# Four GNN layers on eight cores: the calls of four engines put in another order

## The chip, the cores and the metric

The kernel runs on the 8 cores of one Trainium2 chip. The cores work on their own graphs and exchange nothing. The time of a run is the device time of the slowest core in microseconds (us). Before the change the median of 3 runs is 151.75 us (151.1 to 152.67).

## The reference, cut to what matters

There are 32 graphs of 256 nodes with 128 features, and a weighted adjacency of 256 x 256 for each; a core has four graphs. Four layers follow each other, each with a residual and each behind `relu(layernorm(x))`:

```python
h = relu(layernorm(x)); x = x + L0(h, adj)   # elu(gate * D^-1/2 A D^-1/2 h theta + (1 - gate) * h W_h)
h = relu(layernorm(x)); x = x + L1(h, adj)   # softplus(xn W_self + (I - S_out A S_in) xn W_neigh)
h = relu(layernorm(x)); x = x + L2(h, adj)   # silu(rmsnorm((A h + eps h) W1 + b1)) W2 + b2
h = relu(layernorm(x)); x = x + L3(h, adj)   # graph attention, 8 heads
# L3: logits = q_i + k_j + (1 - adj) * -1e9; attn = softmax(leaky_relu(logits)); out = attn @ heads
#     result = sigmoid(concat(out) @ fp_w + fp_b + h)
```

## The kernel before

**Tiles.** A graph is two blocks of 128 nodes on the partitions. Everything of the four graphs stays in SBUF; the kernel reads its inputs once and writes 128 KB for each graph at the end. All arithmetic is in 32-bit floats but for the score products. PSUM's eight banks are two for scores (`ps_s`), one for turned weights and preparations (`ps_t`), one in which attention sums up (`ps_o`), and four (`ps_x`) for the graphs; graph 0 works in the score banks in the first three layers, and graphs 2 and 3 have one bank each.

**Engines and orders.** Every task is a small function on one engine, with the graph `p` as argument (attention also has a unit `u` of two heads, and a half, block or piece). It waits for its inputs on semaphores, works, and raises its own. Each engine's program is a written list of such calls, run strictly in order: 204 tasks on ScalarE behind its DMA issues, 186 on VectorE, 206 on TensorE, 48 on GpSimd. So a task starts when its engine has done all calls before it in the list and its semaphores are there. A wait in one call holds everything behind it in that engine's list. Nothing decides an order at run time.

**Start.** SyncE issues the loads of x and of the adjacency for graphs 0 to 3, then seven small rows for `short_rows`, then `w_neigh` and the large weights (lines 266 to 290). ScalarE issues the weights of the first layer (`load_weights`, line 465). `adj_transpose(p)` (L1431) turns the adjacency as soon as it is in, `adj_evac(p)` (L489) copies it with its column sums, `transpose0` and `relu_ht0` give the normed features, `project(p, r)` multiplies them with three weights (it waits for `w_proj`), `project_out(p, r)` copies it, and `hop0(p)` multiplies the adjacency with it. It needs all of these. `keep_warm(n)` is n products of the identity that nobody reads, fillers for TensorE's clock; each is two matmul instructions. `prep_short()` (L1386) turns the small rows and waits for all seven.

**Layers 0 to 2.** VectorE and ScalarE take turns over the graphs: gate, elu, statistics, normed rows, softplus, hidden layer. GpSimd takes the share that its functions name: `normed_rows` (L375), `gate_mix` (L383, L385), `residual0` and `residual1` (L389, L394), `add_epsilon` (L355), `x_plus_b2` (L362), `mask(p)` (L369: the adjacency made into the additive mask that the first row minimum of graph p waits for), `prep_w1` (L347), `prep_zero` (L332, L336: fills), `features_bias(p)` (L400, L402: first summand of the end result).

**Attention.** For each of 16 units: TensorE's `scores(p, u, i)` for both blocks; VectorE's `row_minimum` (L1125, adds the mask and finds the minimum) twice and `leaky` (L1138); ScalarE's four `exp` (L612); VectorE's `reciprocal` (L1144); GpSimd's `normalise` (L411, four instructions; VectorE does the last two units); TensorE's `turn_weights` (L1601) twice, each followed by a copy, `et_evac` (L623); TensorE's `attend` twice (L1617). The scores lie in a ring of four buffers `S`, the turned weights in two buffers `ET`. `head_features(p, k)` and `g_evac(p, k)` prepare the eight heads' features, which the first `attend` of graph p needs. At the end come `final_in`, `final_sigmoid`, `final_out` and the store.

## Time and profile before

| | us |
|---|---|
| median of 3 runs | 151.75 (151.1 to 152.67) |
| the profiled execution's own time | 153.23 |
| its span, slowest core (6) | 151.4 |
| spans of the eight cores | 146.8 to 151.4 |
| TensorE, VectorE, ScalarE, GpSimd busy on core 6 | 131.0, 118.0, 118.7, 72.8 |

The span runs from a core's first instruction to its last; 1.8 us of the execution's time lie around it. The profile is one execution and is 1.5 us longer than the median run. The page is of core 6. Times in timelines are from the start of that core's span. A task can be several instructions; matmuls of one task overlap, so the busy time of TensorE is not its time at its peak.

### The profile page before, as it was taken

The numbers are of one execution on the slowest core, as the hardware profiler recorded it, in microseconds if no ns is written. First come the engines' busy times: TensorE is split into PE (matmuls) and PEld (weight loads), VectorE is DVE, ScalarE is ACT, GpSimd is POOL, SyncE is SP. The second block draws the span as 40 slices with busy tenths as digits, with TensorE's granted clock in tenths as the row PEclk, the third lists the DMA queues.
The fourth block names the chain that finished last, engine by engine and source line by source line (L and its number), as shares of the span: only waits on it lengthen the run. The fifth ranks groups of instructions, "written<-read, shape, count | busy, mean of one in ns | idle before, by whom it ended". The sixth has DMA issues, their size and how long they took to land.

```text
span 151.4 us, 3074 instructions; the slowest of 8 cores (146.8 to 151.4 us)
## 1 busy us (share of the span) xinstructions
PE 131.0 (87%) x913; PEld 115.1 (76%) x921; DVE 118.0 (78%) x501; ACT 118.7 (78%) x344; POOL 72.8 (48%) x122
## 2 busy tenths in 40 slices
PE   5839995997969899879999979899999997997990
PEld 5739774787857778658698969797998886887990
DVE  2068299999998998789999968778975995974832
ACT  1734897997758995698989969979799997896731
POOL 2010632008863733891041396948419999892000
PEclk9975899999999999999999999999999999999999
DMA  4698920000000000000000000000000000000003
GB/s 133 136 286 174 242 56 2 4 0 0 0 0 4 2 0 0 3 2 6 0 0 5 4 0 0 1 7 0 3 0 2 6 0 0 0 4 0 9 26 104
DMA packets 6669, 4.63 MB, mean 31 GB/s; under 512 B 649, under 2 KB 6270, under 8 KB 6654
## 3 DMA queue, kind: packets, MB, share of 16 engines
q1 hardware_dynamic: 6076, 4.19, 10.9%
q10 hardware_dynamic: 578, 0.26, 0.7%
q8 instruction: 7, 0.11, 0.4%
q14 instruction: 8, 0.07, 0.1%
HBM read 3.88 MB, written 0.52 MB: 29 GB/s over the span
## 4 chain that ended last, share of the span: by engine, by line
DVE 25%; PE 25%; POOL 24%; ACT 9%; issue 8%; DMA 5%; SPq 1%; POOLq 0%; DVEq 0%; ACTq 0%
POOL S L411 14%; PE ps_o L1617 8%; DMA A<-adj_dram 5%; POOL xn L375 5%; PE ps_x L1365 4%; PE ps_t L1601 3%; DVE st L935 3%; PE ps_s L1365 3%; ACT S L612 2%; DVE xn L946 2%; POOL ZH L400 2%; POOL ZH L402 2%; DVE S L1138 2%; PE ps_o L1365 2%; DVE G L1075 2%
## 5 line engine op out<-in xcount | busy, mean ns | idle before, releaser
L411 POOL TENSOR_SCALAR S<-S,rc 128x256 f32<-128x256 f32 x56 | 31.8, 585 | 20.9 <-DVE rc L1144 20.8
L1617 PE MATMUL ps_o<-G,ET 128*128 128x128 f32 x256 | 33.6, 277 | 0.1
L612 ACT ACTIVATE S<-S,nm 128x256 f32<-128x256 f32 x64 | 31.8, 503 | 0.7 <-DVE S L1138 0.7
L1617 PEld LDWEIGHTS ps_o<-G,ET 128*128 128x128 f32 x256 | 31.4, 192 | 1.1 <-issue 0.6
L1125 DVE CUSTOM_DVE_ANT_0 S<-ps_s,A 128x256 f32<-128x256 f32 x64 | 23.9, 419 | 3.6 <-issue 3.5
L1138 DVE SCALAR_TENSOR_TENSOR S<-S 128x1024 f32<-128x1024 f32 x16 | 20.3, 1268 | 0.0
L623 ACT ACTIVATE ET<-ps_t 128x512 f32<-128x512 f32 x20 | 11.8, 591 | 6.6 <-PE ps_o L1617 4.9
L1601 PE MATMUL ps_t<-ident,S 128*128 128x128 f32 x80 | 12.4, 277 | 2.7 <-POOL S L411 2.5
L1365 PE MATMUL ps_o<-ident 128*128 128x128 f32 x62 | 12.3, 349 | 1.7 <-POOL ident L326 1.7
L1601 PEld LDWEIGHTS ps_t<-ident,S 128*128 128x128 f32 x80 | 9.2, 141 | 4.9 <-POOL S L411 3.9
L1365 PEld LDWEIGHTS ps_o<-ident 128*128 128x128 f32 x62 | 11.2, 262 | 1.7 <-POOL ident L326 1.7
L612 ACT ACTIVATION_READ_ACCUMULATOR S<-S,nm 128x1 f32 x64 | 12.5, 195 | 0.0
L1365 PE MATMUL ps_s<-key_rows,qk_cols 128*128 128x512 bf16 x24 | 9.0, 382 | 1.1 <-DMA key_rows<-qk_cols 0.9
L474 ACT ACT_TABLE_LOAD x4 | 5.1, 1283 | 3.2 <-issue 3.2
L1601 PE MATMUL ps_x<-ident,S 128*128 128x128 f32 x48 | 7.2, 273 | 0.1
L580 ACT ACTIVATE G<-ps_x 128x512 f32<-128x512 f32 x12 | 7.1, 590 | 0.0
L369 POOL TENSOR_SCALAR A<-A 128x512 f32<-128x512 f32 x4 | 2.5, 618 | 9.5 <-ACT AT L489 9.3
L1365 PE MATMUL ps_x<-y,AT 128*128 128x128 f32 x48 | 6.5, 279 | 0.4 <-ACT het_gate L604 0.3
L503 ACT ACTIVATE lv<-mv,ln_guard 128x2 f32<-128x2 f32 x12 | 3.5, 290 | 4.0 <-DVE mv L940 4.0
L383 POOL TENSOR_TENSOR mix<-mix,het_gate 128x256 f32<-128x256 f32 x2 | 1.5, 726 | 10.7 <-DVE mix L982 10.6
L1365 PEld LDWEIGHTS ps_x<-y,AT 128*128 128x128 f32 x48 | 5.9, 191 | 0.9 <-ACT y L602 0.8
L935 DVE BATCH_NORM_STATS2 st<-x_in 128x6 f32<-128x128 f32 x8 | 1.9, 278 | 6.0 <-DMA x_in<-x_dram 6.0
(261 smaller groups left out, 365.8 us busy)
## 6 DMA issues: line engine op xcount, KB each, us to landing
A<-adj_dram SPq DMA_DIRECT2D x4, 256.0 KB, 7.9
x_in<-x_dram SPq DMA_DIRECT2D x4, 128.0 KB, 7.3
w_sb<-L_gnn_W_dram SPq DMA_DIRECT2D x2, 256.0 KB, 6.0
G<-L_gnn_fc_w_dram SPq DMA_DIRECT2D x1, 512.0 KB, 7.8
G<-L_gnn_fp_w_dram SPq DMA_DIRECT2D x1, 512.0 KB, 8.9
out_dram<-x_in SPq DMA_DIRECT2D x4, 128.0 KB, 2.0
rmsw_rows<-L_gnn_rms_weight_dram SPq DMA_DIRECT2D x1, 256.0 KB, 7.8
key_rows<-qk_cols SPq DMA_DIRECT2D x12, 4.0 KB
```

The costliest lines, as they stand in the source:

```text
L375: last = pool.tensor_scalar(xn[p][:, r, :], src[:, r, :], mv[p][:, r, 0:1], rs[p][:, r:r + 1], ALU.subtract, ALU.mult)
L411: last = pool.tensor_scalar(weights, weights, rc[n % RING][:, k:k + 1], 1.0, ALU.mult, ALU.mult)
L474: act.preload_act_table_set("natural_log_exp_and_others")
L580: act.activation(G[p][:, k // 2, 4 * (k % 2):4 * (k % 2) + 4, :].rearrange("p h d -> p (h d)"), feature_banks[p][k % 2][:, :], ACT.Copy).t ...
L612: ins = act.activation(scores_, scores_, ACT.Exp, bias=nm[n % RING][:, k:k + 1], scale=-1.0, accum_out=sm[n % RING][:, k:k + 1])
L623: act.activation(ET[j][:, :, :].rearrange("p a n -> p (a n)"), turn_banks[p][j][:, :], ACT.Copy)\
L935: last = dve.bn_stats(st[p][:, r, :], src[:, r, :])
L1125: last = dve.tensor_tensor_reduce(S[n % RING][:, j, i, :], ps_s[i][:, j * N:(j + 1) * N], A[p][:, i, :], 1.0, 3e38, ALU.add, ALU.min, mx[n ...
L1138: dve.scalar_tensor_tensor(out=flat, in0=flat, scalar=SLOPE, in1=flat, op0=ALU.mult, op1=ALU.min)\
L1365: return pe.matmul(dst, left, right, start=start, stop=stop)
L1601: last = pe.transpose(turn_banks[p][j][:, m * N + i * P:m * N + (i + 1) * P], S[n % RING][:, j, i, m * P:(m + 1) * P], ident[:, :])
L1617: last = pe.matmul(ps_o[:, i * D:(i + 1) * D], ET[j][:, m, i * P:(i + 1) * P], G[p][:, m, h, :], start=(h == 0 and i == 0 and m == 0), sto ...
```

## The change

The lists of calls of GpSimd, ScalarE, VectorE and TensorE are permuted. On each engine every call that was there is there again, as often as before (the fillers too), and no function, buffer, semaphore or wait is changed. SyncE's list is as it was. The hunks below are those of GpSimd (whole), of ScalarE (the start, then a part of attention), of VectorE (the start) and of TensorE (the start, then attention of graphs 2 and 3). In the rest most calls move by one to five places, a few by up to twenty.

```diff
@@ -412,53 +412,53 @@
                 last.then_inc(weights_ready, 1)
 
             prep_const()
-            mask(0)
+            prep_zero()
+            normed_rows(2, 0)
             normed_rows(3, 0)
-            normed_rows(2, 0)
             prep_w1()
+            prep_eps()
             gate_mix(2)
-            mask(1)
-            prep_eps()
+            x_plus_b2(0)
+            residual0(2)
             add_epsilon(0)
-            residual0(2)
-            x_plus_b2(0)
             gate_mix(3)
-            prep_zero()
             normed_rows(2, 1)
             residual0(3)
+            mask(1)
             normed_rows(3, 1)
-            mask(3)
             add_epsilon(1)
-            add_epsilon(2)
             residual1(2)
             normed_rows(2, 2)
+            residual1(3)
+            add_epsilon(2)
+            mask(0)
             add_epsilon(3)
-            residual1(3)
+            mask(2)
+            normed_rows(3, 2)
             x_plus_b2(2)
-            mask(2)
             x_plus_b2(1)
-            normed_rows(3, 2)
             features_bias(0)
             normalise(0, 0)
+            features_bias(1)
             normalise(0, 1)
+            x_plus_b2(3)
             normed_rows(2, 3)
-            x_plus_b2(3)
             normalise(0, 2)
             normed_rows(3, 3)
             normalise(0, 3)
             normalise(1, 0)
+            features_bias(2)
             normalise(1, 1)
             normalise(1, 2)
             normalise(1, 3)
             normalise(2, 0)
-            features_bias(1)
+            mask(3)
             normalise(2, 1)
-            features_bias(2)
             normalise(2, 2)
             normalise(2, 3)
             normalise(3, 0)
+            normalise(3, 1)
             features_bias(3)
-            normalise(3, 1)
 
         @block.scalar
         def _(act):
...
@@ -627,32 +627,32 @@
                 act.wait_ge(z_final, p + 1)
                 act.activation(ZH[p][:, :, :], ZH[p][:, :, :], ACT.Sigmoid).then_inc(sigmoid_ready, 1)
 
+            table_log_exp()
             load_weights()
-            table_log_exp()
+            rstd(0, 0)
             prep_rows(0)
-            rstd(0, 0)
-            rstd(1, 0)
             adj_evac(0)
-            adj_evac(1)
             relu_ht0(0)
             degree_roots(0)
+            rstd(1, 0)
+            project_out(0, 0)
+            adj_evac(1)
             rstd(2, 0)
+            project_out(0, 1)
             adj_evac(2)
+            gate_sigmoid(0)
+            relu_ht0(1)
             rstd(3, 0)
-            project_out(0, 0)
-            project_out(0, 1)
-            relu_ht0(1)
-            gate_sigmoid(0)
             degree_roots(1)
             adj_evac(3)
...
-            exp(1, 2, 2)
             exp(1, 2, 3)
             exp(1, 3, 0)
             et_evac(1, 0, 1)
-            cols_evac(3)
-            g_evac(2, 1)
+            g_evac(2, 2)
             et_evac(1, 1, 0)
             exp(1, 3, 1)
+            exp(1, 3, 2)
+            exp(1, 3, 3)
             exp(2, 0, 0)
             et_evac(1, 1, 1)
             exp(2, 0, 2)
             exp(2, 0, 1)
-            exp(1, 3, 2)
-            g_evac(2, 2)
-            exp(1, 3, 3)
             et_evac(1, 2, 0)
+            exp(2, 0, 3)
             exp(2, 1, 0)
+            et_evac(1, 2, 1)
+            exp(2, 1, 2)
+            exp(2, 1, 1)
+            cols_evac(3)
+            et_evac(1, 3, 0)
+            et_evac(1, 3, 1)
+            exp(2, 1, 3)
+            exp(2, 2, 0)
+            exp(2, 2, 1)
+            exp(2, 2, 2)
+            g_evac(2, 3)
+            et_evac(2, 0, 0)
+            exp(2, 2, 3)
             g_evac(3, 0)
-            exp(2, 0, 3)
-            exp(2, 1, 2)
-            et_evac(1, 2, 1)
-            g_evac(2, 3)
-            exp(2, 1, 1)
-            et_evac(1, 3, 0)
-            exp(2, 1, 3)
-            et_evac(1, 3, 1)
-            exp(2, 2, 0)
-            exp(2, 2, 2)
-            exp(2, 2, 1)
-            exp(2, 2, 3)
-            et_evac(2, 0, 0)
             et_evac(2, 0, 1)
             exp(2, 3, 0)
             exp(2, 3, 1)
-            g_evac(3, 1)
             et_evac(2, 1, 0)
             exp(2, 3, 2)
+            exp(2, 3, 3)
             exp(3, 0, 0)
-            exp(2, 3, 3)
             et_evac(2, 1, 1)
-            g_evac(3, 2)
+            exp(3, 0, 1)
             exp(3, 0, 2)
-            exp(3, 0, 1)
             et_evac(2, 2, 0)
             exp(3, 0, 3)
+            g_evac(3, 1)
             exp(3, 1, 0)
             et_evac(2, 2, 1)
+            exp(3, 1, 1)
             exp(3, 1, 2)
-            g_evac(3, 3)
-            exp(3, 1, 1)
             et_evac(2, 3, 0)
             exp(3, 1, 3)
             et_evac(2, 3, 1)
+            g_evac(3, 2)
             exp(3, 2, 0)
             exp(3, 2, 1)
             et_evac(3, 0, 0)
             exp(3, 2, 2)
+            g_evac(3, 3)
+            exp(3, 2, 3)
             exp(3, 3, 0)
+            et_evac(3, 1, 0)
...
@@ -1175,51 +1175,51 @@
             prep_pick()
             prep_guards()
             stats0(0)
-            stats0(1)
             normed0(0)
             row_sums(0)
+            stats0(1)
             degrees(0)
+            row_sums(1)
             stats0(2)
+            normed0(1)
+            row_sums(2)
+            degrees(1)
+            gate_clamp(0)
             stats0(3)
-            row_sums(1)
-            normed0(1)
+            degree_masks(0)
+            hop0_evac(0)
+            prep_short()
+            gate_mix(0)
+            elu_min(0)
+            degree_masks(1)
             row_sums(3)
-            gate_clamp(0)
-            degrees(1)
-            row_sums(2)
-            prep_short()
-            hop0_evac(0)
-            gate_mix(0)
-            degree_masks(1)
-            elu_min(0)
             prep_l1()
-            degree_masks(0)
...
@@ -1623,206 +1623,206 @@
             pe.wait_ge(p_const, 2)
             keep_warm(11)
             adj_transpose(0)
+            transpose0(0)
+            project(0, 0)
             adj_transpose(1)
-            transpose0(0)
+            prep_short()
+            project(0, 1)
+            adj_transpose(2)
+            transpose0(1)
+            hop0(0)
+            adj_transpose(3)
             keep_warm(5)
-            keep_warm(1)
-            adj_transpose(2)
-            project(0, 0)
-            project(0, 1)
-            prep_short()
-            transpose0(1)
-            adj_transpose(3)
-            hop0(0)
+            transpose0(2)
             project(1, 0)
             project(1, 1)
             keep_warm(1)
-            transpose0(2)
             transpose0(3)
             keep_warm(1)
+            project(2, 0)
+            keep_warm(1)
             prep_w1t()
+            keep_warm(1)
             hop0(1)
-            project(2, 0)
+            keep_warm(1)
...
+            head_features(2, 3)
             attend(1, 0, 1)
-            scores(2, 1, 1)
+            scores(2, 2, 0)
             turn_weights(1, 2, 0)
-            head_features(3, 0)
             attend(1, 1, 0)
-            scores(2, 2, 0)
+            scores(2, 2, 1)
             turn_weights(1, 2, 1)
             attend(1, 1, 1)
-            scores(2, 2, 1)
-            head_features(2, 3)
-            scores(2, 3, 0)
             attend(1, 2, 0)
-            scores(2, 3, 1)
             turn_weights(1, 3, 0)
+            columns(3)
             attend(1, 2, 1)
             turn_weights(1, 3, 1)
+            scores(2, 3, 0)
+            scores(2, 3, 1)
+            attend(1, 3, 0)
+            attend(1, 3, 1)
+            scores(3, 0, 0)
+            turn_weights(2, 0, 0)
+            turn_weights(2, 0, 1)
+            scores(3, 0, 1)
+            head_features(3, 0)
+            attend(2, 0, 0)
+            turn_weights(2, 1, 0)
             head_features(3, 1)
-            attend(1, 3, 0)
-            turn_weights(2, 0, 0)
-            attend(1, 3, 1)
-            turn_weights(2, 0, 1)
-            scores(3, 0, 0)
-            scores(3, 0, 1)
-            attend(2, 0, 0)
+            attend(2, 0, 1)
+            turn_weights(2, 1, 1)
             scores(3, 1, 0)
-            turn_weights(2, 1, 0)
             scores(3, 1, 1)
-            turn_weights(2, 1, 1)
-            attend(2, 0, 1)
-            head_features(3, 2)
-            scores(3, 2, 0)
             turn_weights(2, 2, 0)
             attend(2, 1, 0)
+            attend(2, 1, 1)
+            scores(3, 2, 0)
+            turn_weights(2, 2, 1)
             scores(3, 2, 1)
-            turn_weights(2, 2, 1)
-            attend(2, 1, 1)
+            attend(2, 2, 0)
+            turn_weights(2, 3, 0)
+            head_features(3, 2)
+            attend(2, 2, 1)
+            turn_weights(2, 3, 1)
+            scores(3, 3, 0)
+            scores(3, 3, 1)
+            attend(2, 3, 0)
+            turn_weights(3, 0, 0)
             head_features(3, 3)
-            scores(3, 3, 0)
-            turn_weights(2, 3, 0)
-            turn_weights(2, 3, 1)
-            attend(2, 2, 0)
-            scores(3, 3, 1)
-            attend(2, 2, 1)
-            turn_weights(3, 0, 0)
-            attend(2, 3, 0)
             attend(2, 3, 1)
             turn_weights(3, 0, 1)
             turn_weights(3, 1, 0)
             attend(3, 0, 0)
+            attend(3, 0, 1)
             turn_weights(3, 1, 1)
-            attend(3, 0, 1)
```

## Rows read from the trace of the kernel before

**Rows 1.** The page's line of the granted TensorE clock, tenths in 40 slices.

```profile
PEclk9975899999999999999999999999999999999999
```

**Rows 2.** List of cores: span and mean granted TensorE clock.

```profile
core 0: 146.8 us, clock 1.000
...
core 2: 149.5 us, clock 0.989
...
core 6: 151.4 us, clock 0.977
```

**Rows 3.** Timeline of core 6, TensorE, 9 to 19 us: start, us, instruction, wait.

```profile
10.11 1.11 PE L1431 MATMUL ps_x<-ident,A 128*128 128x128 f32 x4 [2.81 <-DMA A<-adj_dram]
...
11.44 2.77 PE L1365 MATMUL ps_o<-ident 128*128 128x128 f32 x12
...
18.12 1.06 PE L1365 MATMUL ps_s<-y,AT 128*128 128x128 f32 x8
```

**Rows 4.** Timeline of core 0, TensorE, 7 to 14 us.

```profile
11.18 0.81 PE L1365 MATMUL ps_s<-w_proj,ht 128*128 128x384 f32 x2
...
12.15 0.23 PE L1386 MATMUL ps_t<-ident,short_rows 20*128 20x20 f32 x1
...
13.03 1.16 PE L1365 MATMUL ps_s<-y,AT 128*128 128x128 f32 x8
```

**Rows 5.** Core 6: one issue, loads with us to landing, first table load.

```profile
7.88 0.36 SPq L266 DMA_DIRECT2D w_l<-L_gnn_W_neigh_dram  x1
...
w_self_sb<-L_gnn_W_self_dram ACTq DMA_DIRECT2D x1, 64.0 KB, 7.1
w_l<-L_gnn_W_neigh_dram SPq DMA_DIRECT2D x1, 64.0 KB, 5.6
...
3.17 1.28 ACT L474 ACT_TABLE_LOAD   x1 [3.17 <-issue]
```

**Rows 6.** Core 6, windows: busy us of PE, PEld, DVE, ACT, POOL; clock, DMA share, GB/s.

```profile
20.00:66.00 46.00, 38.40 (x263) 32.69 (x262) 42.62 (x186) 37.64 (x106) 22.15 (x39) 1.00 0.01 3
90.00:113.00 23.00, 22.36 (x169) 20.02 (x173) 18.19 (x84) 20.58 (x67) 13.38 (x23) 1.00 0.01 2
113.00:137.30 24.30, 22.03 (x169) 19.34 (x170) 19.13 (x80) 22.11 (x71) 23.45 (x34) 1.00 0.01 2
```

**Rows 7.** Core 6, timelines of 22 to 46 us, and the answer for line L1007.

```profile
22.32 1.27 POOL L347 TENSOR_TENSOR w_sb<-w_sb,rmsw_rows 128x512 f32<-128x512 f32 x1 [2.61 <-PE ps_t L1392]
...
24.79 0.48 DVE L1015 TENSOR_SCALAR h_rows<-X,mv_x 128x128 f32<-128x128 f32 x2
...
41.82 0.83 DVE L1015 TENSOR_SCALAR h_rows<-X,mv_x 128x128 f32<-128x128 f32 x2
...
L1007 DVE TENSOR_TENSOR X<-x_in,mix x2: 426/974/1522, 22.4 to 30.8; 128x256 f32<-128x256 f32 x2
```

**Rows 8.** GpSimd's groups (busy, mean ns | idle before), and timelines of 107 to 138 us.

```profile
L400 POOL TENSOR_SCALAR ZH<-xn 128x256 f32<-128x256 f32 x4 | 4.3, 1064 | 0.0
L402 POOL TENSOR_TENSOR ZH<-ZH,bfin_rows 128x256 f32<-128x256 f32 x4 | 4.2, 1054 | 0.3
...
L369 POOL TENSOR_SCALAR A<-A 128x512 f32<-128x512 f32 x4 | 2.5, 618 | 9.5 <-ACT AT L489 9.3
...
113.07 4.74 POOL L411 TENSOR_SCALAR S<-S,rc 128x256 f32<-128x256 f32 x8 [5.47 <-DVE rc L1144]
...
137.33 0.66 PE L1601 MATMUL ps_t<-ident,S 128*128 128x128 f32 x4 [1.26 <-POOL S L411]
```

**Rows 9.** Timeline of core 6, GpSimd and VectorE, 60 to 68 us.

```profile
61.08 0.86 POOL L355 TENSOR_TENSOR AT<-AT,eps_ident 128x128 f32<-128x128 f32 x2
...
62.39 0.73 POOL L394 TENSOR_TENSOR X<-pre,softp 128x256 f32<-128x256 f32 x1 [0.44 <-DVE pre L1039]
...
66.30 0.42 DVE L1125 CUSTOM_DVE_ANT_0 S<-ps_s,A 128x256 f32<-128x256 f32 x1
```

**Rows 10.** The chain that ended last, 100 to 110 us: start, us, what.

```profile
106.50 0.89 PE ps_o L1617 x8
```

More of the change, by code:

```diff
@@ L674, in _ @@
             gate_sigmoid(3)
+            prep_high(0)
             mix1_out(1)
-            prep_high(0)
+            rstd(2, 1)
             zt_evac(0)
-            rstd(2, 1)
             elu_exp(3)
@@ L1670, in _ @@
             transpose1(2)
+            keep_warm(1)
             keep_warm(1)
@@ L1691, in _ @@
             keep_warm(1)
+            head_features(0, 0)
             columns(0)
@@ L1739, in _ @@
-            attend(0, 1, 0)
-            turn_weights(0, 2, 0)
-            queries_keys(2)
-            attend(0, 1, 1)
-            turn_weights(0, 2, 1)
-            scores(1, 2, 0)
-            transpose3(3)
-            columns(2)
-            attend(0, 2, 0)
+            attend(0, 1, 0)
+            queries_keys(2)
+            scores(1, 1, 1)
+            turn_weights(0, 2, 0)
+            attend(0, 1, 1)
+            scores(1, 2, 0)
+            turn_weights(0, 2, 1)
+            attend(0, 2, 0)
@@ L1748, in _ @@
+            columns(2)
+            transpose3(3)
+            head_features(1, 3)
+            scores(1, 2, 1)
             head_features(2, 0)
             turn_weights(0, 3, 0)
-            scores(1, 2, 1)
-            queries_keys(3)
             attend(0, 2, 1)
+            turn_weights(0, 3, 1)
+            head_features(2, 1)
             scores(1, 3, 0)
             scores(1, 3, 1)
-            turn_weights(0, 3, 1)
             attend(0, 3, 0)
             turn_weights(1, 0, 0)
-            head_features(2, 1)
+            attend(0, 3, 1)
@@ L1759, in _ @@
+            queries_keys(3)
             scores(2, 0, 0)
-            columns(3)
-            attend(0, 3, 1)
+            turn_weights(1, 0, 1)
+            attend(1, 0, 0)
             scores(2, 0, 1)
-            turn_weights(1, 0, 1)
+            head_features(2, 2)
+            scores(2, 1, 0)
             turn_weights(1, 1, 0)
-            attend(1, 0, 0)
             turn_weights(1, 1, 1)
-            scores(2, 1, 0)
-            head_features(2, 2)
+            scores(2, 1, 1)
+            head_features(2, 3)
```

239 lines of the change are left out of this document (117 added, 122 removed).

## The prediction

> **What bounds the kernel now.** I read the page's tenths first: TensorE's granted clock dips near the start, to 7 and 5 tenths in the third and fourth of 40 slices, and is full later [rows 1]. The list of cores came next: 146.8 us on core 0, 149.5 on core 2, 151.4 on core 6, and the granted clock falls in the same order [rows 2]. The time is that of the slowest core, so the question is where core 6 loses its 4.6 us. TensorE's timeline of both cores answers it. `hop0(0)`, the first product that needs everything from the start, begins at 18.12 us on core 6 [rows 3] and at 13.03 on core 0 [rows 4]: 5.1 us apart, and the ends are 4.6 apart. A shift of the start is thus carried to the end almost whole. On core 6 TensorE waited 2.81 us for graph 1's adjacency, and then the six filler calls (12 instructions) that stand before `adj_transpose(2)` took 2.77 us at the low clock [rows 3]. `project(0, 0)` stands behind all of it, although it needs none of it.
>
> From 20 to 66 us VectorE is busy 42.62 of 46 us: that stretch is its own [rows 6]. There some of its instructions take several times their usual length while GpSimd works: the two adds of L1007 took 1.52 us, beside GpSimd's 1.27 us multiply, and 0.43; a pair of L1015 took 0.83 us beside GpSimd's fills and 0.48 without [rows 7]. From 90 to 113 us TensorE is busy 22.36 of 23 us, from 113 to 137.3 us 22.03 of 24.3: 2.9 us idle together, so TensorE is nearly the bound; GpSimd is busy 23.45 of the last 24.3 us [rows 6]. What ends TensorE's last wait there, 1.26 us, is GpSimd's scaling of the weights of unit (3, 1) [rows 8]. Behind it TensorE runs almost without a break until 147 us.
>
> **The change part by part.** All four orders are permutations: each engine has the same calls before and after, fillers included (SyncE's order stays, so no transfer is moved past another there). So the work is the same, and the sum consists of waits and of collisions.
>
> *The start.* `transpose0(0)` and `project(0, 0)` move ahead of `adj_transpose(1)`; the six fillers go behind `hop0(0)`; on ScalarE `rstd(1, 0)`, which waits for x of graph 1, no longer stands before `adj_evac(0)`. The new waits are two. `prep_short()` now stands before `project(0, 1)`, and it waits for seven small loads. The trace does not show their landing; they are issued in the same queue just ahead of `w_neigh`, which is issued at 7.88 us on core 6 and lands 5.6 us later, at 13.5 us [rows 5]. I take that as the latest. What follows it in the new order is the second projection, the copy on ScalarE and a transpose or two; on core 0 `hop0(0)` began 1.85 us after the second projection (11.18 to 13.03, with as much between them) [rows 4]: `hop0(0)` comes near 15.5 instead of 18.12, a gain of 2.6 us on core 6. On core 0 `prep_short` ran at 12.15 us without a wait [rows 4], so the loads were in: `hop0(0)` by 14.1 instead of 13.03, 1.1 us worse at most. The slow cores gain, the fast ones don't, and the slow ones count. The second wait: ScalarE's first table load (1.28 us) now stands before its five DMA issues, so `w_proj` is requested 1.28 us later. The last load of that queue, `w_self`, was issued before the table load began at 3.17 us and landed 7.1 us after its issue, so by 10.3; `w_proj`, ahead of it, is in by 11.6 at the latest [rows 5]; that hides under the wait for the small loads until 13.5. If those land early it would cost up to the whole 1.28. Bounds of the start on core 6: nothing and 4.6 us (core 0's start). I take 2.9, 0.3 more than the sum, as the small loads are issued before `w_neigh`. The median run is shorter than the profiled execution by 1.5 us (151.75 against 153.23), which I read as a slowest core nearer to core 2 than to core 6; of the 2.9 that leaves **1.4 us** for the median.
>
> *VectorE's full stretch.* `prep_zero`, whose fills met L1015 (0.35 us lost), goes to the first microseconds, where VectorE waits for loads: 0.35 gained for sure. `prep_w1` stays where its wait puts it, and whether it meets an exposed instruction again (1.09 us lost before) is chance: half of it. `mask(0)` (0.62 us [rows 8]) goes from the start into this stretch and `mask(3)` out of it. Bounds: a loss of 0.62, and a gain of VectorE's 3.38 us idle with the 1.44 of both collisions, 4.8. I take **0.9 us**, nearer to the collisions, as a wait that goes is here usually replaced by the next.
>
> *Attention.* On GpSimd `features_bias(1)` and `(2)` move from the chain of scalings into its idle time before 113 us, `features_bias(3)` behind the last scaling, and `mask(3)` into the chain. The two instructions of one `features_bias` average 1.06 and 1.05 us [rows 8]: 2.1 us leave the way of unit (3, 1) three times, 0.62 enters. That is more than TensorE's 1.26 us wait for it, so this wait goes; the next late thing is TensorE itself. On ScalarE `exp(1, 3, 2)` and `(1, 3, 3)` come before those of unit (2, 0), so GpSimd's unit (1, 3), for which it was idle 5.47 us [rows 8], can start earlier. `head_features(3, k)` and `g_evac(3, k)` move from before about 113 us, where TensorE is full, to after it, where it has idle time; `attend` gets ahead of `scores` in several places. Bounds: nothing and 2.9 us, TensorE's whole idle. I take **1.6 us**: the 1.26, and a fifth of the remaining 1.65. The tail, the last fifteen TensorE calls, keeps nearly its old order: nothing.
>
> Sum: 151.75 - 1.4 - 0.9 - 1.6 = **147.9 us**. Against the profiled execution: 153.23 - 2.9 - 0.9 - 1.6 = 147.8.
>
> The table load, the fills and `x_plus_b2(0)`, which goes ahead of `add_epsilon(0)`, I cost at nothing beyond this: VectorE, TensorE and ScalarE have other work then. `mask(0)` must be done before the first row minimum; it now follows `residual1(3)`, which ended at 63.1 us, and `add_epsilon(2)` (0.86 us), so it would be done near 64.6 [rows 9]; the first row minimum began at 66.30, a cover of 1.7 us, and beyond that each microsecond late is one at the end.
>
> **The rivals.** *More is gained* (0.17): the stretch from 20 to 66 loses both collisions and half of its idle time, 1.44 + 1.7 = 3.1, and the attention all 2.9: 151.75 - 1.4 - 3.1 - 2.9 = 144.4; I put this case at 144.4 to 146.5. For it: every moved call has room somewhere; against: GpSimd's work must still be done beside VectorE's.
>
> *The start gains nothing and TensorE's clock falls* (0.12): the fillers kept TensorE working between graph 1's and graph 2's adjacency, and now it waits there for the small loads with nothing to do, from about 10.8 to 13 us on core 6. The granted clock was 5 tenths in the fourth slice of core 6, the 1.2 GHz level, after the 2.81 us wait [rows 1, 3]. If all cores lose what separates cores 6 and 2, 1.9 us [rows 2], instead of gaining 1.4, the time is 151.75 + 1.9 - 0.9 - 1.6 = 151.2. Against: TensorE has a projection and a transpose in that gap, and fewer fillers run at the low clock. The Trainium skill (TensorE: Matmul & The Clock Gate, section "HAM oscillation — how this bites in real kernels") says that waits for DMA between bursts of matmuls throttle the array again, so that each burst starts cold. That rule speaks against moving the fillers, the dip in rows 1 agrees with it, and by it this rival would be the likelier one.
>
> *Only the start gains* (0.08): collisions change places, and TensorE's idle time reappears elsewhere: 151.75 - 1.4 = 150.3.
>
> *Slower* (0.13): scores come too late. `scores(2, 3, i)`, `(3, 1, i)`, `(3, 2, i)` and `(3, 3, i)` stand two or three calls later than before, behind `attend` (0.89 us each [rows 10]) and `turn_weights`. VectorE starts a unit with them, and the ring of four score buffers closes the loop: minimum, exp, reciprocal, scaling, turning, next scores. VectorE has 23 - 18.19 = 4.8 and 24.3 - 19.13 = 5.2 us idle in the two stretches [rows 6], 10.0 for some eleven units, 0.9 each, and one `attend` uses that up. With two ahead, each of the four units loses 0.9 us or more, and with the wait passed round the ring double: 4 x 0.9 x 2 = 7.2; less 1.4 and 0.9 it is 151.75 + 4.9 = 156.6, and 153.5 with one turn of the loop (+3.6, - 1.4, half of 0.9 kept). It decides from two `attend` ahead of a score whose buffer is free. For: TensorE has only 0.6 us idle in the 23 us before, so it catches nothing up. Against: several scores ((1, 1), (2, 1), (2, 2), (3, 0)) come earlier, and four `head_features` are out of their way.
>
> Forecast 0.50, at 146.5 to 149.9 by itself.
>
> **Numbers.** 147.9 us, the likeliest case. About 1% (1.5 us) is what a measurement of this kernel can tell from no change. Faster by over 1%: forecast and the larger gain, 0.67. Within 1%: the clock's case and the start alone, 0.20. Slower: 0.13. The range 144.5 to 152.6 leaves out the lowest part of the larger gain (0.05) and the slower case (0.13).
>
> **What would show it.** Right: `hop0(0)` of the slowest core begins near 15.5 us, and cores lie closer together; L1007 and L1015 are near 0.43 and 0.24 each; GpSimd's idle before the scaling of (1, 3) is under 3 us, and TensorE's idle from 90 to the last scaling is under 1.5 us. Wrong: `prep_short` is met later than 13.5 us, or TensorE's clock is under 0.9 in a slice on every core (clock); as many long instructions on VectorE from 20 to 66 as before (collisions moved); VectorE waiting over 1 us before L1125 in the last third (late scores).

## Result and profile after

The changed kernel takes 146.97 us, the median of 4 runs (146.06 to 147.49), against 151.55 us (151.1 to 152.67) for the kernel before: a ratio of 0.968, 95% interval 0.960 to 0.976. The profiled execution took 146.6 us. The forecast was 147.9 us, 144.5 to 152.6. Some executions of any of these kernels fall into a slower state of the chip, in which cores of a die show a lower clock; the ratios leave them out, and the profiles of attention_only2 and before_bias_exp below are of executions counted there, so of these two only what lies behind `hop0(0)` is read.

The list of cores and, below it, rows of TensorE's timeline of core 7, now the slowest, 9 to 16 us:

```profile
core 0: 142.0 us, clock 0.997
...
core 6: 144.1 us, clock 0.988
core 7: 144.8 us, clock 0.985
...
9.69 0.60 PE L1431 MATMUL ps_x<-ident,A 128*128 128x128 f32 x4
12.79 0.23 PE L1386 MATMUL ps_t<-ident,short_rows 20*128 20x20 f32 x1 [2.50 <-DMA short_rows<-L_gnn_fc_b_dram]
...
15.09 1.91 PE L1365 MATMUL ps_s<-y,AT 128*128 128x128 f32 x8
```

Against [rows 2] the cores lie closer together. `hop0(0)` of the slowest cores begins at 15.56 (core 6) and 15.09 (core 7) instead of 18.12 [rows 3]; on core 0 it begins at 13.44 instead of 13.03. The wait for the small loads is new: TensorE has nothing to do for 2.50 us here, and for 1.3 to 2.7 us on every core.

The same windows as [rows 6], core 7; columns as there:

```profile
20.00:66.00 46.00, 41.36 (x276) 34.77 (x275) 41.08 (x191) 39.89 (x104) 21.07 (x32) 1.00 0.02 4
90.00:113.00 23.00, 23.00 (x182) 20.77 (x182) 19.51 (x86) 21.03 (x68) 20.36 (x28) 1.00 0.01 2
113.00:137.30 24.30, 24.11 (x197) 22.85 (x197) 20.88 (x79) 22.23 (x69) 12.70 (x23) 1.00 0.01 2
```

TensorE is now busy throughout; GpSimd does more before 113 us (20.36 against 13.38) and half as much after it (12.70 against 23.45). GpSimd's timeline of core 7 there:

```profile
106.82 2.82 POOL L411 TENSOR_SCALAR S<-S,rc 128x256 f32<-128x256 f32 x4 [0.82 <-DVE rc L1144]
109.84 2.88 POOL L411 TENSOR_SCALAR S<-S,rc 128x256 f32<-128x256 f32 x4 [0.20 <-DVE rc L1144]
112.80 0.62 POOL L369 TENSOR_SCALAR A<-A 128x512 f32<-128x512 f32 x1
...
121.00 1.84 POOL L411 TENSOR_SCALAR S<-S,rc 128x256 f32<-128x256 f32 x4 [1.95 <-DVE rc L1144]
124.16 1.86 POOL L411 TENSOR_SCALAR S<-S,rc 128x256 f32<-128x256 f32 x4 [1.32 <-DVE rc L1144]
127.37 1.84 POOL L411 TENSOR_SCALAR S<-S,rc 128x256 f32<-128x256 f32 x4 [1.35 <-DVE rc L1144]
```

The wait of 5.47 us ahead of the scaling of unit (1, 3) [rows 8] is 0.82 (the row at 106.82; the one at 109.84 is unit (2, 0)), and GpSimd now idles before each late scaling. What this means is seen best in the chain of waits. The kernel before, core 6, 112 to 140 us (start, us, what):

```profile
113.07 1.84 POOL S L411 x4
...
115.02 2.79 POOL S L411 x4
117.81 1.05 POOL ZH L400
...
119.64 2.88 POOL S L411 x4
122.53 1.05 POOL ZH L400
...
124.64 4.68 POOL S L411 x8
...
129.71 2.87 POOL S L411 x4
132.59 1.04 POOL ZH L400
...
133.70 1.76 POOL ZH L402
```

From 113.07 us to TensorE's wait at 137.33 [rows 8] the chain does not leave GpSimd except for a few tenths: seven scalings, with the three `features_bias` (L400, L402) among them. The changed kernel, core 7, 100 to 147 us:

```profile
116.43 0.69 PE ps_x L1365 x3
117.12 0.89 PE ps_o L1617 x8
118.01 0.44 PE ps_t L1601 x4
...
136.50 0.89 PE ps_o L1617 x8
```

There the chain is TensorE's from 115 us to the last `attend` (ahead of that ScalarE's and the transfer of graph 3's keys), with nothing of GpSimd in it.

**A ruler for the experiments.** The slowest core's time mixes the start with the rest, so I cut each core's timelines at five places: `hop0(0)`, first row minimum (L1125), first and last scaling on GpSimd (L411), last `attend` (L1617). Each stretch runs from the start of one row to the start of the next. Medians of the eight cores, us; the ratio is to the kernel before on the same chip, with its 95% interval. I call the sum of the four stretches the body.

| kernel | slowest `hop0(0)` | to first minimum | to first scaling | to last scaling | to last attend | body | ratio |
|---|---|---|---|---|---|---|---|
| before | 18.1 | 48.4 | 9.4 | 59.7 | 10.2 | 127.7 | 1 |
| changed | 15.6 | 47.3 | 11.0 | 52.9 | 11.6 | 122.8 | 0.968 (0.960-0.976) |
| start_only | 16.7 | 53.8 | 9.4 | 59.7 | 10.2 | 133.1 | 1.034 (1.031-1.037) |
| start_and_swap | 14.8 | 48.9 | 9.4 | 59.7 | 10.2 | 128.3 | 0.999 (0.995-1.002) |
| attention_old | 15.5 | 47.4 | 10.9 | 58.9 | 10.2 | 127.3 | 1.004 (1.000-1.007) |
| attention_only2 | 17.6 | 48.5 | 9.4 | 54.4 | 11.7 | 124.0 | 0.969 (0.964-0.974) |
| before_bias_moved | 16.0 | 48.5 | 9.4 | 57.0 | 11.1 | 126.0 | 0.983 (0.977-0.989) |
| before_bias_exp | 16.7 | 49.0 | 9.4 | 57.0 | 11.1 | 126.7 | 0.987 (0.981-0.993) |
| bias_in_chain | 15.4 | 47.2 | 11.0 | 55.7 | 11.0 | 125.0 | 0.990 (0.987-0.993) |
| last_bias_in_chain | 15.1 | 47.3 | 11.0 | 54.4 | 10.9 | 123.6 | 0.971 (0.965-0.976) |
| exp_late | 15.3 | 47.3 | 11.0 | 54.9 | 11.7 | 124.8 | 0.980 (0.972-0.988) |
| heads_early | 16.2 | 47.3 | 11.0 | 55.8 | 11.1 | 125.2 | 0.988 (0.981-0.996) |
| short_late | 13.3 | 47.6 | 11.0 | 52.9 | 11.6 | 123.1 | 0.946 (0.939-0.953) |
| fillers_back | 14.8 | 47.2 | 11.0 | 52.9 | 11.7 | 122.8 | 0.960 (0.953-0.968) |

The stretches are medians by themselves, so they need not add exactly. The body fell by 4.9 us: 1.1 less to the first minimum and 6.8 less between the first and the last scaling, of which the stretches on either side gave back 1.6 and 1.4. Fine differences are read from the body. The experiments were measured in four groups on three chips, and the kernel before took 151.0, 152.0, 153.1 and 152.7 us in them.

Medians hide what single cores lose, and the slowest core decides the time. Core 7 of the changed kernel took 48.3 us to the first minimum, the other seven 47.2 to 47.3. One core each in exp_late, short_late, fillers_back and last_bias_in_chain and three in heads_early took 1.5 us more than the others between the first and the last scaling; in the six kernels with TensorE's old order of attention no core did. The cause of these 1.5 us was not looked for.

### The profile page after: what moved, and what is told of

Same layout as the page of the kernel before. It is cut to its first block, busy times and chain, and to the rows that moved or that the text cites. A ratio compares the mean times of both kernels' runs of the same rounds, so it can differ in the third digit from the quotient of the medians.

```text
span 144.8 us, 3082 instructions; the slowest of 8 cores (141.7 to 144.8 us)
## 1 busy us (share of the span) xinstructions
PE 130.0 (90%) x921; PEld 115.1 (79%) x921; DVE 117.3 (81%) x501; ACT 119.0 (82%) x344; POOL 75.7 (52%) x122
## 4 chain that ended last, share of the span: by engine, by line
PE 49%; DVE 15%; ACT 14%; SPq 7%; DMA 7%; issue 4%; POOL 1%; DVEq 0%
PE ps_o L1617 15%; PE ps_x L1365 12%; PE ps_s L1365 8%; SPq L266 7%; PE ps_t L1601 5%; DMA key_rows<-qk_cols 4%; DMA short_rows<-L_gnn_fc_b_dram 3%; ACT S L612 3%; PE ps_x L1601 3%; DVE xn L946 2%; ACT ET L623 2%; DVE st L935 2%; DVE S L1138 2%; ACT G L568 1%; PE ps_x L1369 1%
## 5 line engine op out<-in xcount | busy, mean ns | idle before, releaser
L411 POOL TENSOR_SCALAR S<-S,rc 128x256 f32<-128x256 f32 x56 | 34.0, 625 | 13.4 <-DVE rc L1144 13.3
L1617 PE MATMUL ps_o<-G,ET 128*128 128x128 f32 x256 | 33.1, 276 | 0.0
L1617 PEld LDWEIGHTS ps_o<-G,ET 128*128 128x128 f32 x256 | 31.5, 192 | 1.1
L1125 DVE CUSTOM_DVE_ANT_0 S<-ps_s,A 128x256 f32<-128x256 f32 x64 | 23.9, 419 | 0.7 <-issue 0.4
L1138 DVE SCALAR_TENSOR_TENSOR S<-S 128x1024 f32<-128x1024 f32 x16 | 20.3, 1271 | 0.0
L1365 PE MATMUL ps_s<-key_rows,qk_cols 128*128 128x512 bf16 x32 | 11.5, 384 | 1.2 <-DMA key_rows<-qk_cols 1.1
L1365 PEld LDWEIGHTS ps_o<-ident 128*128 128x128 f32 x62 | 10.4, 241 | 1.7 <-POOL ident L326 1.7
L375 POOL TENSOR_SCALAR xn<-x_in,mv,rs 128x128 f32<-128x128 f32 x4 | 3.5, 877 | 13.3 <-ACT rs L505 13.3
L375 POOL TENSOR_SCALAR xn<-XH,mv,rs 128x128 f32<-128x128 f32 x4 | 5.1, 1285 | 2.6 <-ACT rs L505 2.6
L1365 PEld LDWEIGHTS ps_s<-key_rows,qk_cols 128*128 128x128 bf16 x32 | 3.0, 97 | 4.4 <-DMA key_rows<-qk_cols 2.0
L1365 PE MATMUL ps_x<-w_high,zt_high 128*128 128x512 f32 x12 | 6.3, 524 | 0.0
```

The lines of the kernel that those rows point to most:

```text
L375: last = pool.tensor_scalar(xn[p][:, r, :], src[:, r, :], mv[p][:, r, 0:1], rs[p][:, r:r + 1], ALU.subtract, ALU.mult)
L411: last = pool.tensor_scalar(weights, weights, rc[n % RING][:, k:k + 1], 1.0, ALU.mult, ALU.mult)
L1125: last = dve.tensor_tensor_reduce(S[n % RING][:, j, i, :], ps_s[i][:, j * N:(j + 1) * N], A[p][:, i, :], 1.0, 3e38, ALU.add, ALU.min, mx[n ...
L1138: dve.scalar_tensor_tensor(out=flat, in0=flat, scalar=SLOPE, in1=flat, op0=ALU.mult, op1=ALU.min)\
L1365: return pe.matmul(dst, left, right, start=start, stop=stop)
L1617: last = pe.matmul(ps_o[:, i * D:(i + 1) * D], ET[j][:, m, i * P:(i + 1) * P], G[p][:, m, h, :], start=(h == 0 and i == 0 and m == 0), sto ...
```

## Experiments: which part gains

My theory at this point had three parts: start, layers, attention. Each kernel takes one order up to a call of each engine and the other from there.

**start_only.** The first calls in the new order, GpSimd's list as before:

```
 tensor  calls 1-18 new, 19-206 old     scalar  calls 1-26 new, rest old
 vector  calls 1-24 new, rest old       gpsimd  old
```

> The kernel before with the changed order only in the first calls: TensorE's first 18 calls, ScalarE's first 26, VectorE's first 24; all later calls and all of GpSimd's as before. Theory A (the gain is in three parts, start, layers, attention): the slowest core's hop0(0) comes 1.5 to 2.5 us earlier, the fast cores' at the same time, so 150.1 to 150.6 us, a ratio of 0.990 to 0.994. Rival B (the start is what decides, later parts only follow): nearly the whole gain, a ratio under 0.98. Rival C (the fillers that the new start lets go lower the clock and eat the gain): a ratio of 0.998 or more.

Measured 156.06 us, 3.4% slower. Rival C's open range holds that ratio, but no theory had a reason for it. `hop0(0)` was early (13.3 us in the median), but the layers took 5.4 us more. GpSimd's timeline and the waits of core 0 (waited for, us in total, times, longest):

```profile
16.11 3.19 POOL L375 TENSOR_SCALAR xn<-x_in,mv,rs 128x128 f32<-128x128 f32 x4 [7.28 <-ACT rs L505]
...
PE ps_x L1369 <- POOL xn L375: 3.5, 1, 3.5
```

GpSimd normalises graph 3 before graph 2 in the old list; the new ScalarE list makes graph 3's scale late. So graph 2 stood behind it, and TensorE waited 3.5 us for graph 2. The granted clock fell behind that wait too: between 20 and 24 us it was 0.50 to 0.70 on six of the eight cores, and those six took 53.7 to 55.3 us to the first minimum. Core 6 kept the full clock there and took 52.3.

**start_and_swap.** The same, with that pair in the new order:

```
 gpsimd
-            normed_rows(3, 0)
             normed_rows(2, 0)
+            normed_rows(3, 0)
```

> start_only once more, with one call moved on GpSimd besides: normed_rows(2, 0) ahead of normed_rows(3, 0), as in the changed kernel. Theory F (start_only lost because GpSimd stood 7.3 us before the row scale of graph 3, which ScalarE now computes later, with graph 2 behind it, and TensorE waited 3.5 us for graph 2): TensorE's wait of 3.5 us goes and the time falls from 156 to 150 to 152 us, a ratio of 0.992 to 1.006. Rival G (the new first calls cost by themselves, or at the seam to the old order on the other engines): it stays above 154 us, a ratio over 1.02.

Measured 0.999: theory F. One swapped pair gives 4.8 us of the body back (133.1 to 128.3), the clock with it: it was full from 20 to 24 us on all eight cores. But the new start does not make the kernel faster.

**attention_old** and **attention_only2** are (nearly) complements, cut at the beginning of the attention part:

```
 attention_old    tensor 1-109 new, scalar 1-117 new, vector 1-114 new, rest old
 attention_only2  tensor 1-109 old, scalar 1-108 old, vector 1-114 old, rest new
 both: gpsimd cut at features_bias(0), mask(3) at its old place
```

ScalarE's cut lies at call 108 in the second and not at 117, because with 117 an `exp` would read a score buffer that no wait orders behind the `leaky` that writes it; that kernel has no result.

> The changed kernel with the attention part in the order of the kernel before (TensorE from its call 110, ScalarE from its call 118, VectorE from its call 115, GpSimd from features_bias(0)), and mask(3) on GpSimd at its earlier place. Theory A: start 1.4 and layers 1.2 us stay, the attention's 3 us or more are gone: 148.5 to 149.5 us, a ratio of 0.980 to 0.987. Rival D (what attention gained is only the earlier arrival of its inputs from the layers): nearly the whole gain stays, a ratio under 0.974.

> The kernel before up to the attention part, the changed order in it (TensorE from its call 110, ScalarE from its call 109, VectorE from its call 115, GpSimd from features_bias(0), mask(3) at its earlier place). Theory A: nearly all of the changed kernel's gain is made here: 146.5 to 148.5 us, a ratio of 0.970 to 0.983. Rival D (the new attention order needs the new order of the layers ahead of it): a ratio of 0.99 or more.

Measured 1.004 and 0.969. Start and layers in the new order gain nothing by themselves (theory A wanted 0.980 to 0.987, rival D under 0.974: both missed), and the new attention alone gains all that can be measured. Its body is 3.7 us shorter than before; with the new layers ahead another 1.2 us goes, which the ratios do not resolve. The ratio is worth 4.7 us, 1.0 more than the body, though the start is the old one. In the executions behind it 1.4 cores of eight on average had a mean granted clock under 0.99, against 3.3 in the kernel before on the same chip: a difference of this size comes without any change to the start.

## Experiments: what in the attention gains

**bias_in_chain** and **last_bias_in_chain** undo GpSimd's part in the changed kernel:

```
 gpsimd (bias_in_chain; last_bias_in_chain moves only features_bias(3))
             normalise(0, 0)
-            features_bias(1)
 ...
             normalise(1, 0)
-            features_bias(2)
 ...
             normalise(2, 0)
+            features_bias(1)
             mask(3)
             normalise(2, 1)
+            features_bias(2)
 ...
             normalise(3, 0)
+            features_bias(3)
             normalise(3, 1)
-            features_bias(3)
```

> The changed kernel with GpSimd's features_bias(1), (2) and (3) back at their places in the chain of the scalings, as before: the 1.05 us of each stand ahead of a scaling again. Theory A (the end of attention hangs on GpSimd's chain): 1.0 to 2.5 us more than the changed kernel, a ratio of 0.975 to 0.985, and TensorE waits again for a scaling. Rival E (with the new order of exp, head_features and attend the scalings have slack whatever stands among them): under 0.5 us, a ratio of 0.966 to 0.971.

> The changed kernel with features_bias(3) alone back ahead of normalise(3, 1). GpSimd was idle 1.33 us ahead of that scaling, and the two instructions take 1.07 and 0.73 to 0.99 us. Theory A (only what exceeds GpSimd's idle time counts): 0.4 to 1.0 us more than the changed kernel, a ratio of 0.971 to 0.976. Rival I (the whole 1.8 to 2.1 us shows, as the last bias is what bias_in_chain lost most by): a ratio of 0.980 or more.

Body +2.2 us for all three, +0.8 for the last alone; ratios 0.990 and 0.971. Theory A both times; the first ratio is above the expected one, though the body's loss lies inside the 1.0 to 2.5 us. GpSimd's timeline of core 0, bias_in_chain:

```profile
116.91 1.07 POOL L400 TENSOR_SCALAR ZH<-xn 128x256 f32<-128x256 f32 x1
118.05 1.12 POOL L402 TENSOR_TENSOR ZH<-ZH,bfin_rows 128x256 f32<-128x256 f32 x1
119.16 4.68 POOL L411 TENSOR_SCALAR S<-S,rc 128x256 f32<-128x256 f32 x8
...
125.89 2.10 POOL L400 TENSOR_SCALAR ZH<-xn 128x256 f32<-128x256 f32 x1
```

The idle time before the scalings is nearly gone again.

**before_bias_moved** makes those three moves alone, in the kernel before (the other way round, `features_bias(2)` behind `normalise(1, 0)`).

> The kernel before with three calls of GpSimd moved and nothing else: features_bias(1) behind normalise(0, 0), features_bias(2) behind normalise(1, 0), features_bias(3) behind normalise(3, 1). Theory A (GpSimd's chain, busy without a gap from 113 us to the last scaling, sets the end of attention): 1.5 to 3.5 us less, a ratio of 0.977 to 0.990, TensorE's wait for the scaling gone. Rival H (behind that chain the old orders of exp, scores and attend hold the end just as well): under 0.7 us less, a ratio of 0.995 or more.

Measured 0.983, body -1.7: three calls moved on one engine are half of the gain in the ratio, a third of it in the body. The ratio rests on three of six executions; the median of all six, 150.14 us against 152.04, gives 0.988, so the body is the better measure here. Core 1, GpSimd:

```profile
108.74 4.74 POOL L411 TENSOR_SCALAR S<-S,rc 128x256 f32<-128x256 f32 x8 [5.47 <-DVE rc L1144]
```

The 5.47 us before scaling (1, 3) are still there. So the next question was `exp(1, 3, k)`.

**exp_late** and **before_bias_exp** turn it in either direction:

```
 scalar (exp_late, in the changed kernel)
             exp(1, 3, 1)
-            exp(1, 3, 2)
-            exp(1, 3, 3)
 ...
             exp(2, 0, 1)
+            exp(1, 3, 2)
+            exp(1, 3, 3)
 scalar (before_bias_exp = before_bias_moved, and in the old order)
             exp(1, 3, 1)
+            exp(1, 3, 2)
+            exp(1, 3, 3)
             exp(2, 0, 0)
```

> The changed kernel with ScalarE's exp(1, 3, 2) and exp(1, 3, 3) back behind exp(2, 0, 1), as before; nothing else moved. Theory J (the second part of attention's gain is that the last unit of graph 1 is ready early, so that GpSimd doesn't stand 5.5 us before scaling (1, 3) and then fall behind): GpSimd is idle for 2 us or more there and the time rises by 0.8 to 2.2 us, a ratio of 0.974 to 0.983. Rival K (the scaling comes later, but the slack of the changed order takes it up): under 0.4 us, a ratio of 0.967 to 0.971.

> The kernel before with the three features_bias calls moved on GpSimd (ratio 0.983 by itself) and, besides, exp(1, 3, 2) and exp(1, 3, 3) right behind exp(1, 3, 1) on ScalarE; TensorE and VectorE in the old order. Theory J: GpSimd's idle time of 5.5 us before scaling (1, 3) falls under 2.5 and the time by another 0.8 to 2 us, a ratio of 0.970 to 0.978. Rival K (the rest of the gain lies in TensorE's order): 0.980 to 0.985, as without it.

exp_late: body +2.0, 0.980: theory J. Core 7, GpSimd:

```profile
109.89 5.69 POOL L411 TENSOR_SCALAR S<-S,rc 128x256 f32<-128x256 f32 x8 [3.60 <-DVE rc L1144]
```

before_bias_exp: first scaling to last attend 68.1 us with and without the earlier exps. GpSimd's idle time before (1, 3) fell from 5.47 to 4.57 us on every core, not under 2.5, and the 0.9 us did not reach the end: theory J fell in the old order, and rival K named TensorE without its being shown. GpSimd, ScalarE and VectorE of core 2 tell what held unit (1, 3):

```profile
108.40 1.85 POOL L411 TENSOR_SCALAR S<-S,rc 128x256 f32<-128x256 f32 x4 [4.57 <-DVE rc L1144]
...
105.58 0.19 ACT L612 ACTIVATION_READ_ACCUMULATOR S<-S,nm 128x1 f32 x1
...
107.00 1.22 DVE L1138 SCALAR_TENSOR_TENSOR S<-S 128x1024 f32<-128x1024 f32 x1
108.14 0.17 DVE L1144 RECIPROCAL rc<-sm 128x4 f32<-128x4 f32 x1
```

`exp(1, 3, 3)` is done at 105.8 us, but VectorE's `reciprocal(1, 3)` stands behind `leaky(2, 1)` (L1138) in the old list and runs at 108.14. The changed kernel has it ahead of `leaky(2, 1)`. Either move alone is worth nothing or costs: with the reciprocal early and the exp late, VectorE waits 2.7 us for ScalarE. That the reciprocal's move completes the pair is read from these rows; no kernel was run with it alone in the old order.

**heads_early** puts the third difference back:

```
 tensor                              scalar
 attend(1, 2, 1)                     et_evac(1, 3, 1)
+head_features(3, 0)                +g_evac(3, 0)
 turn_weights(1, 3, 1)               exp(2, 3, 1)
+head_features(3, 1)                +g_evac(3, 1)
 ...                                 ...
```

> The changed kernel with head_features(3, 0) to (3, 3) on TensorE and g_evac(3, 0) to (3, 3) on ScalarE earlier, at about their places of before ((3, 0) behind attend(1, 2, 1), (3, 1) behind turn_weights(1, 3, 1), (3, 2) behind attend(2, 0, 1), (3, 3) behind attend(2, 1, 1)). Theory L (they fill TensorE and ScalarE late in the changed order where the old one left holes): 0.3 to 1.2 us more, a ratio of 0.970 to 0.977. Rival M (their place doesn't matter while TensorE is busy throughout): within 0.3 us, a ratio of 0.966 to 0.970.

The pairs of (3, 2) and (3, 3) move in the same way. Body +2.4, 0.988, twice what theory L allowed. The waits of core 1, 85 to 140 us:

```profile
POOL S L411 <- DVE rc L1144: 10.7, 9, 3.4
DVE fence L843 <- PE ps_s L1365: 4.0, 2, 3.9
...
PEld ps_x L1365 <- ACT G L580: 1.4, 1, 1.4
```

The early products do not only take a hole away from later work: they hold the scores up, VectorE stands 3.9 us before a row minimum (L843 is the small write that stands ahead of it and takes its wait), and GpSimd behind it.

## Experiments: the start

**short_late** and **fillers_back** change one TensorE call each in the changed kernel:

```
 tensor (short_late)                 tensor (fillers_back)
             adj_transpose(1)                    adj_transpose(1)
-            prep_short()            +            keep_warm(6)
             project(0, 1)                       prep_short()
 ...
             hop0(0)
+            prep_short()
```

> The changed kernel with TensorE's prep_short, which waits 1.3 to 2.7 us for the small loads on every core, behind hop0(0) instead of behind adj_transpose(1). Theory N (hop0(0) waits for nothing else there): hop0(0) comes 1 to 2.5 us earlier on every core and the time falls by 0.7 to 1.5 us, a ratio of 0.958 to 0.964. Rival O (the start has slack: a start gained doesn't reach the end, as in attention_old and start_and_swap): the same as the changed kernel, 0.966 to 0.971, or the later w1t and moment columns cost it.

> The changed kernel with six filler products (keep_warm(6)) ahead of prep_short on TensorE, in the wait of 1.3 to 2.7 us for the small loads, where the kernel before had six fillers in its start and the changed one none. Six fillers take about 1.4 us. Theory P (the start gained nothing in the median because the idle TensorE there lets the granted clock fall on one or two cores): hop0(0) comes at 12.6 to 13.8 us on every core, no core shows a slice under 0.9 between 12 and 20 us, and the time falls by 1 to 2 us, a ratio of 0.955 to 0.962. Rival Q (the clock falls on some cores whatever fills that wait): the slowest core's hop0(0) stays near 15 and the ratio near 0.966 to 0.972. If the wait is shorter than the fillers on some cores, those lose up to 0.3 us.

short_late: 144.01 us, 0.946, the fastest kernel of this study and more than theory N hoped for. Core 0, TensorE:

```profile
12.05 1.16 PE L1365 MATMUL ps_s<-y,AT 128*128 128x128 f32 x8
13.14 0.24 PE L1386 MATMUL ps_t<-ident,short_rows 20*128 20x20 f32 x1
```

`prep_short` waits for nothing there, and `hop0(0)` begins between 11.7 and 13.3 us on the eight cores (changed: 13.1 to 15.6). The granted clock fell on one core only (5: 0.61 from 8 to 12 us). The body is 0.3 us longer. The gain over the changed kernel is 0.022 of the ratio, 3.4 us, and 2.9 against exp_late of the same chip less the 2.0 us of its body. The slowest start makes 2.3 of it. The rest fits the clock: in the executions behind the ratio, of eight cores 2, 1, 0 and 1 had a mean granted clock under 0.99, against 2, 4, 4 and 7 of the changed kernel's four. That this is the whole rest is not shown.

fillers_back: 0.960, core 6:

```profile
10.30 1.50 PE L1365 MATMUL ps_o<-ident 128*128 128x128 f32 x12
12.07 0.23 PE L1386 MATMUL ps_t<-ident,short_rows 20*128 20x20 f32 x1 [0.26 <-DMA short_rows<-L_gnn_fc_b_dram]
...
13.86 1.12 PE L1365 MATMUL ps_s<-y,AT 128*128 128x128 f32 x8
```

The fillers cost little, and the granted clock was full from 8 to 20 us on all eight cores, against 0.57 on core 6 and 0.75 on core 7 from 12 to 16 us in the changed kernel. That is one execution each. Over the executions behind the ratios, the cores with a mean granted clock under 0.99 were 1.8 of eight on average with the fillers, and 5.2 in exp_late and 4.8 in heads_early, which have the unfilled wait on the same chip. The ratio, 0.960, is in theory P's range. `hop0(0)` of the slowest core came at 14.82 instead of by 13.8, with the clock full: on that core, 4, the small loads were in only at 13.03. How much the fillers give is not settled, as the intervals of 0.960 and the changed kernel's 0.968 overlap: 1.2 us by these two ratios, 0.4 by the times on this chip (exp_late's 148.86 less the 2.0 us of its body, against 146.47). `prep_short` out of the way gives more, 2.9 to 3.4 us. The rule of the Trainium skill weighed in the prediction (TensorE: Matmul & The Clock Gate, section "HAM oscillation — how this bites in real kernels": waits between bursts of matmuls bring the lower clock back) agrees with these rows.

## Why the prediction was right or wrong

The time (146.97 against 147.9) and the sign were right. The sum -1.4 - 0.9 - 1.6 was not right in its terms: the start gave nothing, and attention gave 2.1 us more than forecast. That these two errors nearly cancel is luck.

- **Start, -1.4.** In the profiled execution `hop0(0)` of the slowest cores came near 15.5 (15.56 and 15.09), and where the old start had been early it came later, within the 1.1 allowed (core 0: +0.4). But 15.5 was forecast as a wait until 13.5 and 2.0 us behind it. The wait ended earlier, at 12.22 (core 6) and 12.79 (core 7), and the rest took 3.34 and 2.30 us at a granted clock of 0.57 and 0.75, against 1.79 on core 0 at the full clock. In the median the term was mis-sized: start_and_swap gained 0.1% with a body 0.6 us longer, so the start is worth 0.8; attention_old lost 0.4% with a body 0.4 shorter, so it costs 0.9. That is 0 within 1 us. Which cores get the lower clock changes from one execution to the next (slowest `hop0(0)` of the four kernels with the old start 16.0 to 18.1, of the eight with the new one and its wait 14.8 to 16.7), so the 18.12 of [rows 3] was an extreme. The table load cost nothing, as forecast: no wait for `w_proj` shows, TensorE waited 1.08 us for ScalarE's `ht` there.
- **The clock rival** (the start gains nothing, the clock falls) named what happened to this term, at a smaller size: 0 instead of -1.4, not +1.9. One profile each suggests the reverse, two cores with a lower clock instead of four. All executions behind the ratios say otherwise: a mean granted clock under 0.99 on 2, 4, 4 and 7 of eight cores in the changed kernel, on average 4.5 in attention_old against 2.4 in the kernel before on the same chip, 3.6 in start_and_swap against 3.3, 5.2 in exp_late against 3.8. With the wait gone (short_late) it is 1.0. So the clock ate at least part of what the earlier `project(0, 0)` gave.
- **VectorE's full stretch, -0.9.** The first minimum came 1.1 us earlier after `hop0(0)`: the size was right. L1007 took 0.42 us both times instead of 1.52 and 0.43 [rows 7]; L1015 still met GpSimd once (0.75 for one of its eight, 0.28 the others). But it went nowhere by itself: the first scaling came 0.4 us later after `hop0(0)` than before (58.2 against 57.8), and attention_old ended at 1.004. The missed step was to carry a gain of this stretch to the end, though the end hung on another engine's chain. Behind the new attention it does arrive: from attention_only2 to the changed kernel the body falls by 1.2 us.
- **Attention, -1.6, bounds 0 and -2.9.** The parts were the right ones: undoing any of the three costs (+2.2, +2.0, +2.4). They are not shares, as together they exceed the 4.9 us that the whole change gained. The size was wrong: -3.7 alone, outside my bound. Two steps failed. First "the next late thing is TensorE itself": I took TensorE, the fullest over both windows together, as the bound, while GpSimd, the fullest of the second with 23.45 us of 24.3 [rows 6], was the chain. What was taken out of it counted beyond TensorE's last wait. I did not read the chain of waits in that window; it shows it at once. Second, "TensorE's whole idle" is not what TensorE can give. The attention of core 1 (first scaling to last attend), before and changed, columns as in [rows 6]:

```profile
72.41:142.32 69.91, 66.31 (x516) 59.73 (x517) 55.08 (x232) 60.60 (x180) 43.19 (x67) 1.00 0.01 4
...
71.43:135.98 64.55, 64.25 (x515) 59.56 (x514) 55.15 (x227) 59.52 (x176) 46.02 (x68) 1.00 0.01 2
```

The same products took 66.31 and then 64.25 us of busy time: 2.06 of the 5.36 us came out of "busy" TensorE. The weight loads tell it better: 59.73 and 59.56 busy, idle 10.18 and 4.99, a difference of 5.19. In [rows 6] the same column left 7.94 us idle from 90 to 137.3, not 2.9: a bound that would have held the 3.7.
- **The checks promised.** GpSimd's idle before scaling (1, 3) under 3 us: 0.82. TensorE's idle from 90 us to the last scaling under 1.5: 0 in the first window, 0.19 in the second. `prep_short` later than 13.5: 12.79 at most. Long instructions: gone on L1007, one left on L1015.
- **Tail, nothing.** Last scaling to last attend became 1.4 us longer: scalings ended earlier than TensorE could use them.
- **Late scores** (the slower case) did not come, but they came closer than L1125 alone shows. VectorE's idle before L1125 in core 1's attention fell from 3.5 to 0.7 us, while its wait for scores moved to L843, the small write ahead of it: 1.9 us in four waits, the longest 1.0, where there was none before. heads_early shows the mechanism is real when work is put ahead of the scores: 3.9 us.
- **Permutations.** I wrote that the same calls make the sum one of waits and collisions. start_only adds what I left out: orders of different engines belong together, and one pair out of step costs 4.8 us.

## What to carry over

Before bounding a gain by an engine's idle time, follow the chain of waits through the stretch; the engine on it is the bound, and shares over a longer window can hide it. TensorE's idle time is no bound on the gain: here the idle time of its weight loads fell by about what the stretch lost, that of its products did not. On an in-order engine, side work (here a bias of 1.8 us) belongs where the engine waits, not among the steps others wait for. Moves on different engines are to be judged in the pairs that depend on each other: here each half of exp and reciprocal gained nothing or lost. And one profile of eight cores is no basis for a term of the start: read the clocks of all executions first.

## What the runs showed of the chip

How long GpSimd's four scalings take depends on what VectorE starts beside them. VectorE and GpSimd of core 6 before:

```profile
119.61 1.21 DVE L1138 SCALAR_TENSOR_TENSOR S<-S 128x1024 f32<-128x1024 f32 x1
...
133.66 1.22 DVE L1138 SCALAR_TENSOR_TENSOR S<-S 128x1024 f32<-128x1024 f32 x1
...
118.93 0.73 POOL L402 TENSOR_TENSOR ZH<-ZH,bfin_rows 128x256 f32<-128x256 f32 x1
119.64 2.88 POOL L411 TENSOR_SCALAR S<-S,rc 128x256 f32<-128x256 f32 x4
...
133.70 1.76 POOL L402 TENSOR_TENSOR ZH<-ZH,bfin_rows 128x256 f32<-128x256 f32 x1
135.44 1.84 POOL L411 TENSOR_SCALAR S<-S,rc 128x256 f32<-128x256 f32 x4
```

Alone the four take 1.84 us and L402 takes 0.73; with a `leaky` (L1138, 1.22 us) started just before, 2.88 and 1.76: 1.04 and 1.03 us more, nearly the whole VectorE instruction, which itself is not longer. The Trainium skill (SBUF — State Buffer, section "🔬 SBUF: two separate sides") describes the port pair that both share as "an exclusive lock, not a bandwidth split", held for the whole instruction, among others by a VectorE instruction with two SBUF inputs; these rows agree. In the last third of the changed kernel `leaky` falls into GpSimd's idle time and the last four scalings take 1.84 to 1.86 us, while over the whole kernel the mean rose from 585 to 625 ns: collisions did not become fewer, they left the chain. No run separates this from the moved biases.
